# Re-ordered engine queues around the folding of the values in a two-layer cross-attention block

**Profiler page.** The page is one execution under the profiler, slowest core; times in us unless marked ns, Lnnn a source line. Parts: engine busy times, 40 slices in busy tenths (PEclk is TensorE's granted clock), DMA queues, the critical chain, the costliest instruction groups (busy, mean ns, idle before and its releaser), DMA issues.

```text
span 932.1 us, 12065 instructions
## 1 busy us (share of the span) xinstructions
PE 908.1 (97%) x4164; PEld 478.3 (51%) x4164; DVE 592.0 (64%) x987; ACT 386.5 (41%) x1012; POOL 373.6 (40%) x399
## 2 busy tenths in 40 slices
PE   7999989999999999998999999999999999999998
PEld 5888623444445788833444444444444444444443
DVE  4988696877775888868788886667542343232112
ACT  1384385565454176367455555544212111111111
POOL 0086224445541039213446774256545425341111
PEclk9999999999999999999999999999999999999999
DMA  9845251345877625312344486710010101001001
GB/s 325 321 169 171 69 135 34 69 80 113 170 176 218 215 98 176 89 24 29 62 79 96 87 190 165 232 23 12 12 57 12 23 34 32 15 12 46 1 1 45
DMA packets 147521, 91.34 MB, mean 98 GB/s; under 512 B 120450, under 2 KB 121090, under 8 KB 146436
## 3 DMA queue, kind: packets, MB, share of 16 engines
q1 hardware_dynamic: 146740, 89.94, 36.1%
q10 hardware_dynamic: 720, 0.62, 0.2%
HBM read 56.99 MB, written 4.19 MB: 66 GB/s over the span
## 4 chain that ended last, share of the span: by engine, by line
PE 88%; DVE 6%; DMA 2%; POOL 1%; issue 1%; ACT 1%; SPq 0%; ACTq 0%; DVEq 0%; POOLq 0%
PE pair L1089 17%; PE kvp L1124 17%; PE pair L1139 17%; PE acc L1109 16%; PE kvp L1032 12%; PE pair L1052 5%; DVE vreg L805 2%; DMA ls<-ctxT_dram 1%; PE acc L1044 1%; PE kvp L1070 1%; PE pair L1070 1%; PE acc L1070 1%; DVE tot L826 1%; DVE mreg L758 1%; DVE qk_bias L979 0%
## 5 line engine op out<-in xcount | busy, mean ns | idle before, releaser
L979 DVE SCALAR_TENSOR_TENSOR qk_bias<-qk_bias,up 128x512 f16<-128x512 f32 x64 | 73.9, 1155 | 194.3 <-POOL qk_bias L541 194.3
L1139 PE MATMUL pair<-mreg,qk_bias 128*128 128x512 f16 x768 | 176.1, 379 | 2.5 <-DVE qk_bias L979 2.4
L1089 PE MATMUL pair<-mreg,hT 128*128 128x512 f16 x768 | 170.6, 379 | 1.1 <-issue 1.1
L684 ACT ACTIVATE qk_bias<-kvp,vec,dn_f 128x512 f32<-128x512 f32 x64 | 49.8, 778 | 209.5 <-PE kvp L1124 209.2
L1124 PE MATMUL kvp<-mreg,vreg 128*128 128x512 f16 x576 | 132.1, 379 | 0.0
L620 ACT ACTIVATE ls<-ls,ntop 128x64 f32<-128x64 f32 x512 | 125.2, 333 | 0.0
L1139 PEld LDWEIGHTS pair<-mreg,qk_bias 128*128 128x128 f16 x768 | 74.9, 98 | 93.7 <-DVE qk_bias L979 3.8
L1089 PEld LDWEIGHTS pair<-mreg,hT 128*128 128x128 f16 x768 | 75.0, 98 | 92.7 <-issue 2.7
L1109 PE MATMUL acc<-vreg,pt_hi 128*128 128x512 f16 x512 | 115.7, 379 | 0.5 <-DMA pt_hi<-ph 0.5
L541 POOL TENSOR_SCALAR qk_bias<-qk_bias,up 128x512 f16<-128x512 f32 x64 | 45.6, 713 | 166.5 <-ACT qk_bias L684 166.2
L1124 PEld LDWEIGHTS kvp<-mreg,vreg 128*128 128x128 f16 x576 | 56.4, 98 | 68.0
(11 more groups left out here) (103 smaller groups left out, 1188.4 us busy)
## 6 DMA issues: line engine op xcount, KB each, us to landing
vreg<-weights_dram SPq DMA_DIRECT2D x48, 512.0 KB, 6.1
ls<-w_dram SPq DMA_DIRECT2D x32, 256.0 KB, 3.4
mreg<-weights_dram SPq DMA_DIRECT2D x15, 512.0 KB, 5.4
x<-x_dram SPq DMA_DIRECT2D x4, 1024.0 KB, 5.6
vreg<-w_dram SPq DMA_DIRECT2D x4, 1024.0 KB, 5.4
mreg<-w_dram SPq DMA_DIRECT2D x4, 1024.0 KB, 7.0
y_dram<-x SPq DMA_DIRECT2D x16, 256.0 KB, 2.1
ls<-ctxT_dram ACTq DMA_DIRECT2D x4, 128.0 KB, 5.8
```

What stands on the lines that cost most here:

```text
L684: a.activation(g32[:, f % 2], kvp[f % 2][:], ACT.Gelu, scale=dn_f[:, 0:1], bias=vec[:, o:o + 1]).then_inc(s_gelu, 1)
L979: v.scalar_tensor_tensor(gh[:, slot, 1], g32[:, slot], up[:, UP_G:UP_G + 1], gh[:, slot, 0], ALU.mult, ALU.subtract).then_inc(s_g, 1)
L1089: last = t_.matmul(pairs[slot][:, grp * BLK:(grp + 1) * BLK], hT[:, slot, half * C + c, :], m16[:, grp * GH:(grp + 1) * GH, b, c, mhalf, : ...
L1139: last = t_.matmul(pairs[q // 2][:, (q % 2) * BLK:(q % 2 + 1) * BLK], gh[:, f % 2, half, q * P:(q + 1) * P], w[:, whalf], start=(f == 0 an ...
```

**Old kernel.**

- median of 3 runs: 935.98 us (934.16 to 937.71)
- profiled execution: 933.96 us, of it a span of 932.1 us
- TensorE (PE) busy: 908.1 us (97%)
- VectorE (DVE) busy: 592.0 us (64%)
- ScalarE (ACT) busy: 386.5 us (41%)
- GpSimd (POOL) busy: 373.6 us (40%)
- chain that ended last: PE 88%, DVE 6%, DMA 2%, others 1% each or less

**Task.**

```python
def _cross_attention(q_in, kv_in, wq, bq, wk, bk, wv, bv, wo, bo, bias_k, bias_v):
    qh = (q_in @ wq + bq).reshape(b, q_len, H, K)
    kh = (kv_in @ wk + bk).reshape(b, t, H, K)
    vh = (kv_in @ wv + bv).reshape(b, t, H, K)
    kh = concatenate([kh, broadcast(bias_k)], axis=1)
    vh = concatenate([vh, broadcast(bias_v)], axis=1)
    weights = softmax(einsum('bqhk,bthk->bhqt', qh, kh) / sqrt(K))
    ctx = einsum('bhqt,bthk->bqhk', weights, vh).reshape(b, q_len, H * K)
    return ctx @ wo + bo

# x: (4, 512, 512), context: (4, 64, 512), H = 16, K = 128, F = 2048
x = x + _cross_attention(layer_norm(x, ...), context, ...)       # layer 1
x = x + _cross_attention(layer_norm(x, ...), context, ...)       # layer 2
h = gelu(layer_norm(x, ...) @ w_fc1 + b_fc1) @ w_fc2 + b_fc2
return x + h
```

**Change tried.** Each queue keeps its work, in another order. The folding starts after the logits of tile 0 rather than after those of tile 1; the two halves of tile 1's logits stand inside it (after block 8 and block 13). ScalarE's and VectorE's queues follow: tile 1's exponentials come after the folding's last high part, its sums after tile 2's logits. The second scale of M is made in pieces between low parts of M. Two offset products move from the K stage to the M stage; 5 looks instead of 8 lie in the M stage, 11 instead of 8 in the V stage. The context's four loads and the first two weight loads are issued over two queues, three on each. In the MLP's first batch the rows of the second batch are prepared one block later, and the low part of gelu block 1 is written earlier. The row sum (`crow`) goes through the other `acc` bank and is waited for at tile 1 instead of tile 0.

```diff
 # SyncE queue, start
-            for h in range(2):
-                sp.dma_start(mreg[:, h, 0:BLK], w_d[0, WK, h]).then_inc(s_wk0[h], 16)
+            for c in range(C // 2):
+                sp.dma_start(cT[:, c, :], ctx_d[:, c * BS:(c + 1) * BS]).then_inc(s_ctx0[c], 16)
+            sp.dma_start(mreg[:, 1, 0:BLK], w_d[0, WK, 1]).then_inc(s_wk0[1], 16)
...
 # ScalarE queue, start
-            for c in range(C):
+            act.dma_start(mreg[:, 0, 0:BLK], w_d[0, WK, 0]).then_inc(s_wk0[0], 16)
+            for c in range(C // 2, C):
                 act.dma_start(cT[:, c, :], ctx_d[:, c * BS:(c + 1) * BS]).then_inc(s_ctx0[c], 16)
...
 # ScalarE queue, folding
-                rows_hi(base + 2)
-                exps(base)
                 act.wait_ge(s_vwsc, l + 1)
                 act.wait_ge(s_csum, H * (l + 1))
-                vw_hi(l, 0)
-                vw_hi(l, 1)
+                vw_hi(l, 0, 3)
+                rows_hi(base + 2)
+                vw_hi(l, 3, 8)
+                exps(base)
+                vw_hi(l, 8, 17)
                 probs_hi(base)
-                vw_hi(l, 2)
+                vw_hi(l, 17, 21)
+                rows_hi(base + 3)
+                vw_hi(l, 21, B * J)
                 exps(base + 1)
-                vw_hi(l, 3)
-                rows_hi(base + 3)
-                for j in range(4, J):
-                    vw_hi(l, j)
...
 # ScalarE queue, MLP (GpSimd and VectorE likewise)
-                    if b + 1 < B and f < 12 and f % 3 == 2:
-                        hi_mlp(TPB * (b + 1) + f // 3)
+                    e = f - 1 if b == 0 else f
+                    if b + 1 < B and 0 <= e < 12 and e % 3 == 2:
+                        hi_mlp(TPB * (b + 1) + e // 3)
...
 # VectorE queue, K stage
-                    offset_bias(l, 2 * j)
-                    offset_bias(l, 2 * j + 1)
+                    if j < J - 1:
+                        offset_bias(l, 2 * j)
+                        offset_bias(l, 2 * j + 1)
...
 # VectorE queue, M stage (m_lo_and_scale: the 8 low parts of two heads,
 # with one step of m_scale behind each)
-                    if h == GH - 2:
-                        m_scale(l, 1)
-                    m_lo(l, h)
-                    if h % 2:
-                        look_mag(l, h // 2)
+                    if h < 2:
+                        m_lo(l, h)
+                        offset_bias(l, H - 2 + h)
+                    elif h == GH - 2:
+                        m_lo_and_scale(l, h, 1)
+                    elif h != GH - 1:
+                        m_lo(l, h)
+                    if h == 3:
+                        look_mag(l, 0)
+                    if h % 2 and h > GH:
+                        look_mag(l, (h - GH) // 2 + 1)
...
 # VectorE queue, V stage (M_LOOKS = 5)
-                    if j < J // 2:
-                        look_mag(l, J + 2 * j)
-                        look_mag(l, J + 2 * j + 1)
+                    for n in range(M_LOOKS + 2 * j, min(M_LOOKS + 2 * j + 2, FC)):
+                        look_mag(l, n)
...
 # VectorE queue, folding
+                tile_logits(base, 0)
                 norm_rows(base + 2)
-                row_stats(base + 3)
-                tile_top(base)
                 ...
                 dve.wait_ge(s_vwsc, l + 1)
-                vw_lo(l, 0)
-                tile_sums(base)
-                vw_lo(l, 1)
-                tile_top(base + 1)
-                vw_lo(l, 2)
-                probs_lo(base)
+                tile_logits(base, 1)
+                row_stats(base + 3)
+                vw_lo(l, 0, 5)
+                tile_maxima(base)
+                vw_lo(l, 5, 7)
                 norm_rows(base + 3)
                 row_stats(base + 4)
-                vw_lo(l, 3)
-                tile_sums(base + 1)
-                for j in range(4, J):
-                    vw_lo(l, j)
+                vw_lo(l, 7, 8)
+                tile_sums(base)
+                vw_lo(l, 8, 16)
+                tile_logits(base + 1, 0)
+                vw_lo(l, 16, 21)
+                tile_logits(base + 1, 1)
+                vw_lo(l, 21, 29)
+                tile_maxima(base + 1)
+                vw_lo(l, 29, 30)
+                probs_lo(base)
+                vw_lo(l, 30, B * J)
                 for i in range(2, T):
-                    tile_top(base + i)
+                    if i == 2:
+                        tile_logits(base + 2, 0)
+                        tile_logits(base + 2, 1)
+                        tile_sums(base + 1)
+                        tile_maxima(base + 2)
+                    else:
+                        tile_top(base + i)
...
 # VectorE queue, MLP
-                    g_lo(n)
+                    if n != 1:
+                        g_lo(n)
                     if n == 0:
                         tile_out(ATT - 1)
                         w_lo(MLP_AHEAD + 1)
                         w_lo(MLP_AHEAD + 2)
+                        g_lo(1)
...
 # TensorE queue
                 logits(base)
-                logits(base + 1)
-                for j in range(J):
-                    vw_pair(l, j)
+                vw(l, 0, 8)
+                logits_of(base + 1, 0)
+                vw(l, 8, 13)
+                logits_of(base + 1, 1)
+                vw(l, 13, B * J)
                 pe.wait_ge(s_csum, H * (l + 1))
-                pe.wait_ge(s_vlo, B * J * l + 27)
-                t_.matmul(acc[0][:], ones[:, 0:1].to_broadcast([P, P]), crow[:], start=True, stop=True).then_inc(s_crowmm, 1)
+                pe.wait_ge(s_vlo, B * J * l + 28)
+                t_.matmul(acc[1][:], ones[:, 0:1].to_broadcast([P, P]), crow[:], start=True, stop=True).then_inc(s_crowmm, 1)
```

More of the change, by code:

```diff
@@ L37 @@
 VW_BANKS = 6
+M_LOOKS = 5
 V_BQ, V_BK, V_BV, V_BIASK, V_BIASV, V_LNS = 0, H, 2 * H, 3 * H, 4 * H, 5 * H
@@ L533, in _ @@
                     n = FC * b + f
-                    m = TPB * (b + 1) + f // 3
-                    more = b + 1 < B and f < 12
-                    if more and f % 3 == 2:
+                    e = f - 1 if b == 0 else f
+                    m = TPB * (b + 1) + e // 3
+                    more = b + 1 < B and 0 <= e < 12
+                    if more and e % 3 == 2:
                         lo_mlp(m)
@@ L542, in _ @@
                                     ALU.mult, ALU.mult).then_inc(s_ghi, 1)
-                    if more and f % 3 == 0:
+                    if more and e % 3 == 0:
                         rstd_mlp(m)
-                    if more and f % 3 == 1:
+                    if more and e % 3 == 1:
                         affine_mlp(m)
@@ L605, in w_hi, with vw_hi @@
                 a.activation(dst[:, 0], src, ACT.Copy, scale=up[:, col:col + 1]).then_inc(s_whi, 1)
[L607 to L611, removed]
+            def vw_hi(l, first, end):
+                for k in range(first, end):
+                    j, b = divmod(k, B)
+                    act.wait_ge(s_vwmm, B * (J * l + j) + (1 if b == 0 else B))
+                    a.activation(v16[:, b, j, 0], vw_bank[k % VW_BANKS], ACT.Copy,
                                  scale=up[:, UP_VW:UP_VW + 1]).then_inc(s_vhi, 1)
@@ L645, in _ @@
                         rows_hi(base + 1)
-                rows_hi(base + 2)
-                exps(base)
                 act.wait_ge(s_vwsc, l + 1)
                 act.wait_ge(s_csum, H * (l + 1))
-                vw_hi(l, 0)
-                vw_hi(l, 1)
+                vw_hi(l, 0, 3)
[3 more added lines that the diff above has]
+                vw_hi(l, 8, 17)
                 probs_hi(base)
-                vw_hi(l, 2)
+                vw_hi(l, 17, 21)
+                rows_hi(base + 3)
+                vw_hi(l, 21, B * J)
                 exps(base + 1)
-                vw_hi(l, 3)
-                rows_hi(base + 3)
-                for j in range(4, J):
-                    vw_hi(l, j)
                 act.wait_ge(s_crowmm, l + 1)
-                a.activation(crow[:], acc[0][:], ACT.Copy).then_inc(s_crow, 1)
+                a.activation(crow[:], acc[1][:], ACT.Copy).then_inc(s_crow, 1)
                 for i in range(2, T):
@@ L752, in m_scale, with m_lo_chunk @@
                                      ALU.mult))
+            def m_lo_chunk(l, h, c):
+                dve.wait_ge(s_mhi, 2 * (H * l + h) + c // 2 + 1)
+                last = v.scalar_tensor_tensor(m16[:, h, :, c, 1, :],
+                                              pairs[h % 2][:, c * BS:(c + 1) * BS].rearrange("p (b s) -> p b s", b=B),
+                                              msc[:, h // GH, c:c + 1], m16[:, h, :, c, 0, :],
+                                              ALU.mult, ALU.subtract)
+                if c % 2:
+                    last.then_inc(s_mlo, 1)
@@ L754, in m_lo @@
             def m_lo(l, h):
-                n = H * l + h
                 for c in range(C):
[L757 to L763, removed]
+                    m_lo_chunk(l, h, c)
@@ new lines, in mark, with marked, m_lo_and_scale @@
+            def mark(instruction):
```

(77 more changed lines are left out.)

**Estimate beforehand.** The prediction took TensorE to bound the kernel, busy 908.1 of 932.1 us, so only its gaps could be won. Its terms, 6.6, 2.0, 1.0 and 0.7 us, summed to 10.3 us; it forecast 926 us, range 920 to 932.

**After the run.** The edit saved 1.0% of the run time.

The changed kernel takes 925.85 us (median of 4, 924.31 to 927.87) against 935.07 us before (4 runs, 932.95 to 937.71): ratio 0.9897, 95% interval 0.9871 to 0.9923, or 9.2 us less. The time lies on the forecast to 0.15 us. Several of the terms behind it do not.

What follows compares the result with a forecast made beforehand.

Steps and rivals of the forecast that it cites:

- The folding: Folding of values with output weights, once per layer: starting one logits tile earlier wins 3.3 us per layer, 6.6 together.
- three full engines can't mesh: In the folding, TensorE, VectorE and ScalarE are too full to mesh perfectly; of some 5 us lost per layer, 3.3 taken.
- The named way to the other side: Looks moved into the value stage delay maximum and scale; folding stretches lose about 2 us each, near 937 us; slower 0.04.
- The first loads: Waits for context, 7.0 us in all: the first loads may give 0.7 us.
- the reload of layer 2: Of the 7.0 us waiting for context, 4.1 us is the reload for layer 2 and stays.
- The second scale of M: The wait behind the second scale, 2.3 us in two, is filled with low parts, giving 1.0 us.
- The MLP's second fc2 block: The wait for the second fc2 block, 2.4 us once, should nearly go, giving 2.0 us.

**Why the prediction was right, and where its terms were not.**

The main cause of the faster time is the new order of the folding: put alone into the kernel before, it took 929.07 us against 934.75, a ratio of 0.9931 (0.9906 to 0.9956), some 6 of the 9.2 us.

- **The folding, forecast at 6.6 us: right for the order, wrong for the change.** Alone it shortened the way from tile 0's to tile 2's logits from 44.2 to 39.5 us per layer, next to TensorE's own 5.2 + 5.2 + 27.5 + 1 = 38.9 us, and 2.5 us in all came back as a wait of tile 4's logits for their transposed rows. So the fear that three full engines can't mesh was unfounded; what came back came behind the folding. Within the whole change the way took 44.7 and 42.1 us, a net of -0.5 and +2.2.
- **The named way to the other side, late looks that delay the scale, did happen in part, and the sum put it at nothing.** The looks moved into the V stage delayed the maximum (it began 9.3 us after V's matmuls ended, 3.5 us in the kernel before), so TensorE stood 3.2 and 2.3 us in front of folding block 4 and lost about 1.7 us more at half clock behind the longer wait. With the looks put back and everything else kept the kernel took 921.9 us, and the way from tile 0's to tile 2's logits was 39.5 us in both layers. The looks' new place costs about 4 us.
- **The first loads, forecast at 0.7 us: mis-sized, from a misread row.** The largest of three waits for context, 4.1 us, was taken for the reload of layer 2. It was the beginning of the span (TensorE's first matmul at 4.13 us); the reload accounts for 0.2 us, and 2.7 us stood inside the first K stage, where the third context piece landed only 7.5 us after its issue. With the loads over two queues K ended 5.2 us sooner. About 3 us of that reached the end: the changed kernel with the old loads took 929.09 us. In the kernel before, the new loads alone gave nothing that could be measured (ratio 1.0003, 0.9978 to 1.0028): TensorE then waited 4.7 us for VectorE's first low parts of M and slowed to half clock. What keeps that wait at 2.1 us in the changed kernel is not settled between its shorter K stage on VectorE and the time of the first maximum.
- **The second scale of M, forecast at 1.0 us for both layers: right in kind, and more than that.** The wait went in both. In layer 2 that gave 1.3 us; in layer 1 a new wait of 2.1 us for the first low parts stood in its place, as TensorE came there sooner. With the old loads in the changed kernel that wait is absent, and M takes 34.6 us in layer 1 where it took 36.0.
- **The MLP's second fc2 block, forecast at 2.0 us: right.** The wait of 2.4 us is gone and the lead grows by 2.0 us there; with the folding's order alone and with the loads alone, which both lack the MLP's new order, the wait stayed (2.4 and 2.3 us). The MLP's part and that of M's second scale were not run alone.

Two errors cancelled in part: about 2.5 us too little for the loads against about 4 us for the looks' place, which the sum left out. The starting point helped too: the forecast sum of 10.3 us, taken from the 935.98 us known then, gives 925.7, while the 9.2 us measured count from 935.07. That the order of the folding would be the largest gain was right; that 926 us were met to 0.15 us was luck. How the looks' cost divides between the queue of loads and VectorE's own time is only partly settled: the transposes ahead of the last look loads took 3.0 us of waits away, but the kernel took 925.11 us, not clearly less.

**What to carry to other kernels.**

Look up when the single waits behind a total happened before calling one of them unavoidable: the start of a program and a reload can share a row. When a change frees one engine, ask which engine paces the stage that it now enters sooner; here the loads paid inside the change and gave nothing alone, where TensorE waited 4.7 us for VectorE in the next stage, and an order worth 6 us was held up by harmless-looking reductions whose loads stood in front of two transposes in an in-order queue. If several moves are made at once, measure them apart: the best kernel of this study is the change without one of its parts.

**What the runs showed that was not expected.**

**A cross-partition maximum costs GpSimd a start of its own.** The maximum for layer 1's folding scale came 6.85 us after GpSimd's instruction before it in the changed kernel, 6.90 before the change and 6.84 with the looks back, though its input had been ready for 5.0 us in the changed kernel and for 1.6 before; in layer 2 it came 5.96 us (changed) and 5.78 us (before) after that instruction. The first one of the program came between 9.3 and 13.8 us after the instruction before it. Where GpSimd had been idle longer, it followed its input at once, as in GpSimd's timeline of the changed kernel (input at 39.88 us):

```profile
40.14 0.37 POOL L429 PARTITION_ALL_REDUCE gm<-lm  x1 [12.45 <-DVE lm L743]
47.68 0.68 POOL L477 TENSOR_SCALAR ph<-vreg,vec 128x512 f32<-128x512 f32 x1 [7.17 <-issue]
```

The next ordinary instruction, too, came 7.2 us behind it. The Trainium skill, "GPSIMD Engine Reference", section 2.1 "Instruction dispatch", says that the first call of a freshly loaded GpSimd kernel pays about 6 us for loading its code. The trace agrees in size, with 5.8 to 6.9 us, and here it recurs at the maxima (eight MODIFY_POOL_CONFIG records stand beside the seven of them); that it is code that is loaded, no row shows.

**A wait of TensorE can cost more than itself.** TensorE's clock in the changed kernel behind the wait of 3.2 us that ended at 110.79 us (start:end, length, busy time and instructions of PE, PEld, DVE, ACT, POOL, then the granted clock):

```profile
111.00:112.50 1.50, 1.50 (x6) 0.40 (x5) 1.47 (x4) 1.50 (x4) 0.00 (x0) 0.50 0.04 11
112.50:114.00 1.50, 1.50 (x6) 0.52 (x4) 1.50 (x4) 0.92 (x2) 0.00 (x0) 0.50 0.00 0
114.00:115.00 1.00, 1.00 (x6) 0.44 (x4) 1.00 (x3) 0.00 (x0) 0.00 (x0) 0.85 0.00 0
115.00:116.00 1.00, 1.00 (x6) 0.17 (x2) 0.96 (x2) 0.00 (x0) 0.71 (x1) 1.00 0.00 0
```

The granted clock falls to 0.50, that is 1.2 of 2.4 GHz. The same followed the wait of 4.7 us with the loads alone, and one of 2.35 us at the MLP's start with the folding alone (0.50 from 603 to 605 us), where the kernel before kept its clock at 1.00 behind an equal wait. The Trainium skill, "TensorE: Matmul & The Clock Gate", Part 1, describes the half clock as the default that activity lifts; the trace agrees in the two levels. The half clock also goes with much of the spread between executions: of 25 of the kernel before, the eleven at a mean clock of 1.000 took 932.87 to 934.59 us, the eleven at 0.998 took 934.51 to 936.80, and the three at 0.995 about 941.
